# Attention over a graph: products of the identity ahead of PE's waits

## The chip, the cores and the metric

The kernel runs on one core of a Trainium2 chip. The metric is device time in microseconds of one execution. The kernel before takes 9172.81 us (median of 3 runs, 9167.3 to 9173.32).

In what follows PE is TensorE (PEld its weight loads), DVE is VectorE, ACT is ScalarE, POOL is GpSimd and SP is SyncE, which only issues DMAs here. L1100 is line 1100 of the kernel before.

## The reference

A graph has 6250 nodes with 64 features and 206250 edges. Two networks follow one another, each with a layer norm ahead of it and the input added behind it.

The first sends a message over each edge: two products with a SiLU each, summed by source node, and then a small network per node.

The second is attention in two layers, and the change is in it. For one layer:

```
h = (x @ W).reshape(n, heads, ch)
e = leaky_relu(sum(h * a_src)[src] + sum(h * a_dst)[dst])
alpha = softmax of e over the edges that share a dst
out[dst] = sum over these edges of h[src] * alpha
```

Layer 0 has 4 heads of 32 channels, layer 1 has one head of 64.

## The kernel before

The edges are kept in the order of their target node and cut into 452 groups of 512 edges (4 columns of 128). All edges of a group have their targets within one tile of 128 nodes. The edge network runs first: a stage that gives each edge a first product and writes it to memory (lines 926 to 955 on PE), then the stage with the messages (MLP, lines 957 to 1004). Each attention layer then goes once over all 452 groups.

Per attention layer the work is a pipeline written out by hand. Every engine runs the same loop over steps (`attention_pipeline`: 16 steps written out, then a loop with 8 steps in its body, then the rest written out). In step t an engine works on several groups at once: `of(k)` is the group t - k, and an engine's instructions stand in one fixed order. Semaphores tie the engines together, with counts worked out from the group's number. What each engine does in a step:

- SP loads the numbers of the edges' end nodes, 8 groups ahead at most.
- POOL issues four indirect DMAs (L690), each of which gathers 128 rows of the table of node values. A buffer of 8 groups holds the rows, so a gather waits for the messages (L1576) of the group 8 before it.
- PE turns the one-hot matrix of group t - 1 (L1072, four 128x128 transposes) and the gathered rows' codes (L1076, four more, after waiting for the gather). For group t - 5 it looks up the target's share and the new shift with 12 products of 2 to 8 columns (L1088), into bank 5; for that it waits for DVE's new shifts (`max_step`) and until DVE has read the bank for the group before (`logit_step`, whose last step is L1567). For group t - 7 it sums the messages (L1100, four float32 products of 132 columns in layer 0 and 65 in layer 1, each of them two records in the trace), into bank 6. For group t - 2 it shows the logit shares of all nodes in a tile's lanes (L1117, one product with 512 columns per head, 28 or 19 rows deep), into banks 0 to 3 in layer 0 and 0 or 1 in layer 1.
- DVE takes the maximum over L1117's banks (L1490 in layer 0, L1486 in layer 1), keeps a running shift per node in about ten small steps, works out the logits (L1556 to L1567), multiplies the rows with the weights (L1576), and adds up the sums (L1588, L1593). Once per loop round it loads 24 bucket numbers into registers; the instruction behind that is L1516.
- ACT makes the one-hot matrices (L829, L836), takes the exponentials (L820, L843), and copies PE's transposes out of the banks (L853, L855).

PE's order within a step is: turn (L1072, L1076), look up (L1088), sum (L1100), show (L1117).

Of the kernel before, what the change touches and what calls it, by code (L numbers as in the profile page):

```python
# [19 lines left out]
P = 128  # L20
# [7 lines left out]
U = 4  # L28
# [21 lines left out]
SLOTS = 8  # L50
MAX_STEPS, LOGIT_STEPS, SLOT_STEPS, OWN_STEPS = 10, 4, 7, 5
NO_GROUP = GROUPS + 1
Z_SPARE = (NO_GROUP + 1) * GE
Z_ROWS = Z_SPARE + SLOTS * GE
N_WEIGHTS = 19
# [119 lines left out]
def gnn_kernel(nc, x, ids_in, src_in, dst_next, rec_in, ew1, eb1, ew2, eb2, nw1, nb1, nw2, nb2,  # L175
               W1, a_src1, a_dst1, b1, W2, a_src2, a_dst2, b2, out):
    ctx = ExitStack()
    with ctx:
        def sb(name, shape, dt=F32):
            return ctx.enter_context(nc.sbuf_tensor(name, shape, dt))[tuple(slice(None) for _ in shape)]  # L180
# [27 lines left out]
        ident_b = sb("ident_b", [P, P], BF16)  # L208
# [159 lines left out]
        ps = [ps_all[:, 512 * n:512 * (n + 1)] for n in range(8)]  # L368
# [3 lines left out]
        def S(name):  # L372
            if name not in s:
                s[name] = sem(name)
            return s[name]
# [26 lines left out]
        def _(sp):  # L402
# [31 lines left out]
            with sp.Fori(0, NB) as t:  # L434
                to = sp.value_load(blank_at[0:1, bass.ds(t, 1)], min_val=0, max_val=NO_GROUP * GE)
                sp.dma_start(z_s[bass.ds(to, GE), :].rearrange("(p u) w -> p (u w)", u=U), blank.rearrange("p u w -> p (u w)")
# [45 lines left out]
            sp.wait_ge(S("slot_step"), SUPER * SLOT_STEPS)  # L482
            starts = Rounds(sp, mybir.EngineType.SP, first_row, NO_GROUP * GE, 0, SLOTS)

# [46 lines left out]
        def _(pool):  # L531
# [19 lines left out]
                      allow_small_or_imprecise_dtypes=True).then_inc(S("const1"), 1)  # L551
            pool.iota(spare, [[P, SLOTS * U]], base=Z_SPARE, channel_multiplier=1,
                      allow_small_or_imprecise_dtypes=True).then_inc(S("const1"), 1)
# [312 lines left out]
        def _(pe):  # L866
# [16 lines left out]
            for b in range(len(BATCHES) + 1):  # L883
# [6 lines left out]
                if b > 0:  # L890
# [3 lines left out]
                    for u, t in enumerate(BATCHES[b - 1]):  # L894
                        pe.matmul(ps[2 + (b - 1) % 2][:, u * F_HID:(u + 1) * F_HID], tile_t[0:F_IN, (b - 1) % 2, 0, u * P:(u + 1) * P],
                                  w_dst, start=True, stop=True)
                        mm = pe.matmul(ps[4][:, u * F_HID:(u + 1) * F_HID], tile_t[0:F_IN, (b - 1) % 2, 0, u * P:(u + 1) * P],
                                       w_src, start=True, stop=True)
# [9 lines left out]
            for k in range(3):  # L908
                mm = pe.matmul(ps[4 + k][:, 0:lone], gap_wide[0][0:NT - 1, :], reached[0:NT - 1, k * lone:(k + 1) * lone],
                               start=True, stop=True)  # L910
# [96 lines left out]
            for b in range(len(BATCHES) + 2):  # L1007
# [8 lines left out]
                if 0 < b <= len(BATCHES):  # L1016
                    c = b - 1
                    n = len(BATCHES[c]) * P
# [5 lines left out]
                if b > 1:  # L1024
# [4 lines left out]
                    for u, t in enumerate(BATCHES[c]):  # L1029
                        mm = pe.matmul(ps[6 + c % 2][:, u * F_IN:(u + 1) * F_IN], mid_t[:, c % 2, u * P:(u + 1) * P], w_out,  # L1030
                                       start=True, stop=True)
                    mm.then_inc(S("node_out"), 1)

            for n, (heads, ch) in enumerate(LAYERS):
                row, width = row_words(heads, ch), heads * ch
                k_in = F_IN if n == 0 else F_HID
                node_in = hs if n == 0 else acc[:, 0:NT * F_HID].rearrange("p (t f) -> p t f", t=NT)
                before = n * len(BATCHES)
                pe.wait_ge(S("gat_in"), n + 1)
                for b in range(len(BATCHES) + 1):  # L1040
                    if b < len(BATCHES):
                        if b > 1:
                            pe.wait_ge(S("gat_tt"), before + b - 1)
                        for u, t in enumerate(BATCHES[b]):
                            mm = pe.transpose(ps[b % 2][0:k_in, u * P:(u + 1) * P], node_in[:, t, :], ident)
                        mm.then_inc(S("gat_t"), 1)
                    if b > 0:
                        c = b - 1
                        pe.wait_ge(S("gat_tt"), before + b)
                        if c > 1:  # L1050
                            pe.wait_ge(S("gat_copied"), before + c - 1)
                        for u, t in enumerate(BATCHES[c]):
                            mm = pe.matmul(ps[2 + c % 2][:, u * width:(u + 1) * width], tile_t[0:k_in, c % 2, 0, u * P:(u + 1) * P],
                                           gat_w[n], start=True, stop=True)
                        mm.then_inc(S("gat_mm"), 1)

                step = CODE_WORDS + row
                pe.wait_ge(S("table_ready"), n + 1)
                pe.wait_ge(S("codes_in"), 1)

                def attend(of):


                    g = of(1)
                    if g is not None:
                        r = g.slot(SLOTS)
                        bank = ps[(4, 7)[g.slot(2)]].bitcast(BF16)
                        if g.back(2).exists():
                            pe.wait_ge(S("turned_copied"), g.back(2).done(2))
                        pe.wait_ge(S("a_hot_ready"), g.done())  # L1070
                        for u in range(U):
                            pe.transpose(bank[:, u * P:(u + 1) * P], a_hot[:, r, u, :], ident_b)  # L1072
                        pe.wait_ge(S("code_ready"), g.done(2))
                        pe.wait_ge(S(f"gathered_{r}"), g.uses(SLOTS, 16 * U))
                        for u in range(U):
                            mm = pe.transpose(bank[:, GE + u * P:GE + (u + 1) * P],  # L1076
                                              g_rows[:, r, u * step:u * step + P // 2].bitcast(BF16), ident_b)
                        mm.then_inc(S("turned"), 1)

                    g = of(5)  # L1080
                    if g is not None:
                        pe.wait_ge(S("max_step"), g.done(MAX_STEPS))
                        if g.back(1).exists():
                            pe.wait_ge(S("logit_step"), g.back(1).done(LOGIT_STEPS))
                        lk = look[:, g.slot(4), 0:6 * heads].rearrange("p (k w) -> p k w", k=3)
                        for u in range(U):
                            for part in range(3):
                                mm = pe.matmul(ps[5][:, u * 2 * heads:(u + 1) * 2 * heads], turned[:, g.slot(SLOTS), 0, u * P:(u + 1) * P],  # L1088
                                               lk[:, part, :], start=(part == 0), stop=(part == 2))
                        mm.then_inc(S("looked_up"), 1)  # L1090

                    g = of(7)
                    if g is not None:
                        out_w = width + heads
                        pe.wait_ge(S("a_hot_f_ready"), g.done())
                        pe.wait_ge(S("msg_ready"), g.done())
                        if g.back(1).exists():
                            pe.wait_ge(S("a_added"), g.back(1).done())
                        for u in range(U):
                            mm = pe.matmul(ps[6][:, 0:out_w], a_hot_f[:, g.slot(4), u, :], g_msg[:, g.slot(4), u * out_w:(u + 1) * out_w],  # L1100
                                           start=(u == 0), stop=(u == U - 1))
                        mm.then_inc(S("a_summed"), 1)

                    g = of(2)
                    if g is not None:
                        pe.wait_ge(S("turned_copied"), g.done(2))
                        for h in range(heads):
                            if heads > 1:  # L1110

                                if h % 2 == 0 and g.back(1).exists():
                                    pe.wait_ge(S(f"max_taken{h // 2}"), g.back(1).done())
                            elif g.back(2).exists():
                                pe.wait_ge(S("max_taken0"), g.back(2).done())
                            bank = ps[h] if heads > 1 else ps[g.slot(2)]
                            mm = pe.matmul(bank, picks[n][:, h, :], turned[0:CODE + 3 * heads, g.slot(SLOTS), 1, :], start=True, stop=True)  # L1117
                            if h % 2 == 1 or heads == 1:
                                mm.then_inc(S(f"shown{h // 2}"), 1)

                attention_pipeline(pe, 7, attend, n)

        @block.vector
        def _(dve):
# [79 lines left out]
            link(dve.scalar_tensor_tensor(blank_at[:, 0:NT], first_group[0:1, 0:NT], float(GE), total[1][0:1, 0:NT], ALU.mult, ALU.add))  # L1204
            link(dve.memset(blank_at[:, NT:NB], NO_GROUP * GE))
            dve.sem_inc(S("blanks_known"), 1)
# [83 lines left out]
            behind, number = start_f[:, 0:ROW_GROUPS], group_no[32:33, 0:ROW_GROUPS]  # L1290
            link(dve.tensor_scalar(behind, number, first_group[32:33, NT:NB], float(2 * NO_GROUP), ALU.is_ge, ALU.mult))
            link(dve.tensor_tensor(behind, behind, number, ALU.max))
            link(dve.tensor_scalar(first_row, behind, float(NO_GROUP), float(GE), ALU.min, ALU.mult))
            dve.sem_inc(S("chunks_ready"), 1)
# [364 lines left out]
```

## Time and profile before

| | |
|---|---|
| median of 3 runs | 9172.81 us |
| profiled execution | 9175.25 us |
| its span, first to last instruction | 9173.7 us |
| mean granted clock of TensorE | 0.703 |
| busy: PE, PEld, DVE, ACT, POOL | 77%, 60%, 66%, 53%, 69% |

The granted clock is given as a share of 2.4 GHz: 1.0 is that level, 0.5 is 1.2 GHz, and a mean in between is a mixture of the two. The first attention layer takes its steps from about 4350 to 6745 us, the second from about 6855 to 9153 us. Busy shares over the whole span mix stages with different limits, so the rows are given by stage. Matmuls are pipelined and their ends are modelled, so that the durations of neighbouring records overlap; the distance between their starts is the better price.

### The profile page before, as it was taken

The numbers are of one execution on the slowest core, as the hardware profiler recorded it, in microseconds if no ns is written. First come the engines' busy times: TensorE is split into PE (matmuls) and PEld (weight loads), VectorE is DVE, ScalarE is ACT, GpSimd is POOL, SyncE is SP. The second block draws the span as 40 slices with busy tenths as digits, with TensorE's granted clock in tenths as the row PEclk, the third lists the DMA queues.
The fourth block names the chain that finished last, engine by engine and source line by source line (L and its number), as shares of the span: only waits on it lengthen the run. The fifth ranks groups of instructions, "written<-read, shape, count | busy, mean of one in ns | idle before, by whom it ended". The sixth has DMA issues, their size and how long they took to land.

```text
span 9173.7 us, 232222 instructions
## 1 busy us (share of the span) xinstructions
PE 7037.3 (77%) x51014; PEld 5502.8 (60%) x51015; DVE 6077.1 (66%) x27239; ACT 4887.5 (53%) x11854; POOL 6338.1 (69%) x7563
## 2 busy tenths in 40 slices
PE   2466666666679999995999999999957777777776
PEld 2355555555568888883566666666635555555554
DVE  7777742222234444444999999999967776676766
ACT  4122233333335455552676767767637777777775
POOL 0377777777777777771777777777737777777775
PEclk9988888888889999996555555555555555555555
DMA  4222222222222222221222222222341111111114
GB/s 141 46 55 55 55 59 60 59 60 60 59 77 80 81 81 80 80 79 25 55 55 54 55 54 54 54 54 55 53 27 28 28 28 28 28 28 28 28 28 27
DMA packets 990523, 491.42 MB, mean 54 GB/s; under 512 B 830665, under 2 KB 841468, under 8 KB 990140
## 3 DMA queue, kind: packets, MB, share of 16 engines
q0 software_dynamic: 168832, 302.29, 15.1%
q1 hardware_dynamic: 701756, 169.41, 10.0%
q10 hardware_dynamic: 119840, 18.68, 1.2%
q8 instruction: 31, 0.51, 0.0%
q14 instruction: 64, 0.52, 0.0%
HBM read 356.46 MB, written 151.48 MB: 55 GB/s over the span
## 4 chain that ended last, share of the span: by engine, by line
PE 24%; issue 24%; POOL 24%; DVE 17%; DMA 6%; DVEq 2%; ACT 1%; POOLq 1%; SPq 0%; ACTq 0%
POOL z_s L640 18%; POOL arena L690 6%; DMA arena<-table,arena 5%; PE ps_all L965 5%; PE ps_all L975 4%; PE ps_all L1100 3%; PE ps_all L992 3%; PE ps_all L989 2%; DVE shift L1531 2%; DVE arena L1535 2%; DVE arena L1490 2%; PE ps_all L1076 1%; DVE arena L1576 1%; PE ps_all L1001 1%; PE ps_all L977 1%
## 5 line engine op out<-in xcount | busy, mean ns | idle before, releaser
L690 POOL DMA_INDIRECT arena<-table,arena x3616 | 3479.3, 962 | 1497.8 <-issue 983.5
L640 POOL DMA_INDIRECT z_s<-arena x1660 | 1758.1, 1059 | 852.4 <-issue 504.2
L1100 PE MATMUL ps_all<-arena 128*128 128x132 f32 (+1 forms) x7232 | 1805.1, 428 | 1.8 <-DVE acc L1593 1.8
L1100 PEld LDWEIGHTS ps_all<-arena 128*128 128x128 f32 x7232 | 1603.0, 324 | 2.6 <-issue 2.6
L829 ACT ACTIVATE arena<-lanes_b,arena 128x128 bf16<-128x128 bf16 x3616 | 1147.3, 387 | 416.7 <-DVE arena L1464 388.5
L1490 DVE TENSOR_REDUCE arena<-ps_all 128x2 f32<-128x1024 f32 x904 | 1096.8, 1213 | 18.3 <-PE ps_all L1117 18.3
L1117 PE MATMUL ps_all<-arena,pick 28*128 28x512 bf16 (+1 forms) x2260 | 1072.1, 591 | 1.8 <-DVE arena L1490 1.8
L1076 PE MATMUL ps_all<-ident_b,arena 128*128 128x128 bf16 x3616 | 537.6, 301 | 651.1 <-DMA arena<-table,arena 445.9
L745 ACT ACTIVATE arena<-ps_all 18x512 f32<-18x512 f32 x415 | 243.6, 587 | 1379.9 <-PE ps_all L952 1376.4
L853 ACT ACTIVATE arena<-ps_all 28x512 bf16<-28x512 bf16 (+1 forms) x904 | 523.4, 579 | 720.1 <-PE ps_all L1076 720.1
L1386 DVE TENSOR_TENSOR arena<-lanes,arena 128x512 f32<-128x512 f32 x452 | 325.4, 720 | 758.4 <-PE ps_all L965 758.4
L950 PE MATMUL ps_all<-ident_b,arena 128*128 128x128 bf16 x1660 | 189.3, 246 | 829.0 <-DVE arena L1334 827.3
L1076 PEld LDWEIGHTS ps_all<-ident_b,arena 128*128 128x128 bf16 x3616 | 353.1, 135 | 768.6 <-DVE arena L1477 403.0
L1341 DVE CAST arena<-arena 128x4 f32<-128x4 int32 x415 | 73.2, 176 | 1042.7 <-DMA z_s<-arena 1042.6
L1072 PEld LDWEIGHTS ps_all<-ident_b,arena 128*128 128x128 bf16 x3616 | 301.8, 127 | 649.4 <-issue 642.7
L950 PEld LDWEIGHTS ps_all<-ident_b,arena 128*128 128x128 bf16 x1660 | 109.6, 107 | 909.0 <-DVE arena L1334 769.5
L1072 PE MATMUL ps_all<-ident_b,arena 128*128 128x128 bf16 x3616 | 533.9, 301 | 102.9 <-ACT arena L836 102.9
L935 PE MATMUL ps_all<-w_edge,arena 128*128 128x128 f32 x3320 | 602.3, 340 | 9.3 <-issue 9.2
L836 ACT ACTIVATE arena<-arena 128x512 bf16<-128x512 bf16 x904 | 568.9, 629 | 30.9 <-ACT arena L829 0.4
L1088 PE MATMUL ps_all<-arena 128*128 128x8 bf16 (+1 forms) x10848 | 446.7, 169 | 179.0 <-DVE arena L1567 173.1
L935 PEld LDWEIGHTS ps_all<-w_edge,arena 128*128 128x128 f32 x3320 | 542.6, 247 | 66.6 <-issue 43.0
L1088 PEld LDWEIGHTS ps_all<-arena 128*128 128x128 bf16 x10848 | 426.7, 108 | 232.9 <-DVE arena L1567 193.0
(260 smaller groups left out, 16049.3 us busy)
## 6 DMA issues: line engine op xcount, KB each, us to landing
arena<-z_s SPq DMA_DIRECT2D x452, 264.0 KB, 2.7
arena<-table,arena POOLq DMA_INDIRECT x3616
arena<-rec_d SPq DMA_DIRECT2D x1660, 10.0 KB
z_s<-arena POOLq DMA_INDIRECT x1660
rec_d<-in_rec ACTq DMA_DIRECT2D x1, 16160.0 KB, 58.2
arena<-ids_d SPq DMA_DIRECT2D x904, 4.0 KB
arena<-pos_d ACTq DMA_DIRECT2D x830, 0.5 KB
arena<-pos_d SPq DMA_DIRECT2D x830, 0.5 KB
```

Of the source, the lines that this page charges most:

```text
L640: pool.indirect_dma_start(z_s, bass.IndirectOffsetOnAxis(ap=slot[:, g.slot(SLOTS), u:u + 1], axis=0), z_out[:, g.slot(SLOTS), u, :], None) ...
L690: pool.indirect_dma_start(g_rows[:, r, u * step + CODE_WORDS:(u + 1) * step], None, tables[n], bass.IndirectOffsetOnAxis(ap=ids[:, r, 0, u ...
L829: act.activation(lane_gap[:, g.slot(2), u, :], lanes_b, ACT.Square, bias=neg_lane[:, g.slot(4), u:u + 1]).then_inc(S("lane_gap_ready"), 1)
L836: act.activation(a_hot[:, g.slot(SLOTS)], lane_gap[:, g.slot(2)], ACT.Relu, scale=-1.0, bias=1.0).then_inc(S("a_hot_ready"), 1)
L853: act.activation(turned[0:CODE + 3 * heads, g.slot(SLOTS), 1, :], bank[0:CODE + 3 * heads, GE:2 * GE], ACT.Copy).then_inc(S("turned_copied ...
L935: pe.matmul(ps[2 + r][:, u * P:(u + 1) * P], x_t[:, g.slot(4), u * P:(u + 1) * P], w_edge, start=(u == 0), stop=False, skip_group_check=True)
L1072: pe.transpose(bank[:, u * P:(u + 1) * P], a_hot[:, r, u, :], ident_b)
L1076: mm = pe.transpose(bank[:, GE + u * P:GE + (u + 1) * P], g_rows[:, r, u * step:u * step + P // 2].bitcast(BF16), ident_b)
L1088: mm = pe.matmul(ps[5][:, u * 2 * heads:(u + 1) * 2 * heads], turned[:, g.slot(SLOTS), 0, u * P:(u + 1) * P], lk[:, part, :], start=(part ...
L1100: mm = pe.matmul(ps[6][:, 0:out_w], a_hot_f[:, g.slot(4), u, :], g_msg[:, g.slot(4), u * out_w:(u + 1) * out_w], start=(u == 0), stop=(u = ...
L1117: mm = pe.matmul(bank, picks[n][:, h, :], turned[0:CODE + 3 * heads, g.slot(SLOTS), 1, :], start=True, stop=True)
L1490: dve.tensor_reduce(part_max[:, g.slot(4), 2 * pair:2 * pair + 2], ps_all[:, pair * 1024:(pair + 1) * 1024].rearrange("p (h e) -> p h e", ...
```

## The change

A helper `fill` is added to PE's part of the attention. It issues FILL[n] products, 1 in layer 0 and 2 in layer 1: the weights are the bf16 identity, the moving operand is the same identity read four times over (128x512), and the result goes to the bank that the next product will overwrite (its first product there starts a new sum). Nobody reads what a fill has written. It is called at four places of a step: ahead of the wait for the one-hot matrix (L1072), ahead of the wait for the new shifts (L1088), ahead of the waits for the messages (L1100), and ahead of the first product of L1117. So that a fill doesn't write into a bank that is still being read, the waits for the bank are moved ahead of it at two places: `logit_step` now comes before `max_step`, and `a_added` before `a_hot_f_ready` and `msg_ready`.

```diff
+FILL = (1, 2)
...
+                def fill(bank):
+
+                    for _ in range(FILL[n]):
+                        pe.matmul(bank.rearrange("p (u f) -> p u f", u=U), ident_b, ident_b.unsqueeze(1).broadcast_to([P, U, P]),
+                                  start=True, stop=True)
...
                             pe.wait_ge(S("turned_copied"), g.back(2).done(2))
+                        fill(ps[(4, 7)[g.slot(2)]])
                         pe.wait_ge(S("a_hot_ready"), g.done())
...
-                        pe.wait_ge(S("max_step"), g.done(MAX_STEPS))
                         if g.back(1).exists():
                             pe.wait_ge(S("logit_step"), g.back(1).done(LOGIT_STEPS))
+                        fill(ps[5])
+                        pe.wait_ge(S("max_step"), g.done(MAX_STEPS))
...
+                        if g.back(1).exists():
+                            pe.wait_ge(S("a_added"), g.back(1).done())
+                        fill(ps[6])
                         pe.wait_ge(S("a_hot_f_ready"), g.done())
                         pe.wait_ge(S("msg_ready"), g.done())
-                        if g.back(1).exists():
-                            pe.wait_ge(S("a_added"), g.back(1).done())
...
                             bank = ps[h] if heads > 1 else ps[g.slot(2)]
+                            if h == 0:
+                                fill(bank)
                             mm = pe.matmul(bank, picks[n][:, h, :], turned[0:CODE + 3 * heads, g.slot(SLOTS), 1, :], start=True, stop=True)
```

## Rows read from the trace of the kernel before

**Rows 1.** The page: busy us and share of each engine; clock in 40 slices.

```profile
PE   7037.3 (77%) x51014; PEld 5502.8 (60%) x51015; DVE 6077.1 (66%) x27239; ACT 4887.5 (53%) x11854; POOL 6338.1 (69%) x7563
...
PEclk9988888888889999996555555555555555555555
```

**Rows 2.** Busy time by stretch: first edge stage, MLP, layer 0, layer 1.

```profile
core 0: us, PE busy (x) PEld busy (x) DVE busy (x) ACT busy (x) POOL busy (x), PEclk, DMA share, GB/s
400.00:1850.00 1450.00, 902.17 (x6329) 795.72 (x6328) 819.57 (x2814) 438.21 (x791) 1131.49 (x1046) 0.84 0.27 57
...
2480.00:4040.00 1560.00, 1481.17 (x12225) 1283.22 (x12225) 682.79 (x1418) 740.15 (x1320) 1130.58 (x2224) 0.97 0.29 79
4400.00:6600.00 2200.00, 2034.29 (x13345) 1344.91 (x13344) 2118.86 (x10015) 1539.05 (x4171) 1613.46 (x1671) 0.55 0.26 55
6850.00:9050.00 2200.00, 1637.66 (x12599) 1289.03 (x12599) 1539.95 (x10001) 1558.25 (x4349) 1669.20 (x1742) 0.50 0.20 28
```

**Rows 3.** Groups by line, 4400 to 6600: busy us, mean ns | idle before, releasers.

```profile
L690 POOL DMA_INDIRECT arena<-table,arena x1671 | 1613.9, 966 | 586.6 <-issue 516.8 <-DVE arena L1576 61.6 <-PE ps_all L1076 8.2
L1490 DVE TENSOR_REDUCE arena<-ps_all 128x2 f32<-128x1024 f32 x834 | 1011.7, 1213 | 0.0
```

**Rows 4.** Waits, 4400 to 6600: us in total, times, longest us.

```profile
DVE arena L1516 <- issue: 72.2, 52, 1.5
```

**Rows 5.** Groups by line, 6900 to 9050.

```profile
L690 POOL DMA_INDIRECT arena<-table,arena x1702 | 1631.3, 958 | 518.9 <-issue 398.2 <-DVE arena L1576 120.7
...
L1076 PE MATMUL ps_all<-ident_b,arena 128*128 128x128 bf16 x1700 | 252.2, 303 | 544.0 <-DMA arena<-table,arena 349.7 <-DVE arena L1477 185.3 <-DVE arena L1475 9.0
```

**Rows 6.** Gathers (L690) in windows of 50 us: POOL busy (count), PEclk, DMA.

```profile
5200.00:5250.00 50.00, 36.79 (x39) 0.50 0.26 55
...
5700.00:5750.00 50.00, 36.13 (x38) 0.62 0.26 54
...
6000.00:6050.00 50.00, 37.74 (x40) 0.64 0.28 57
```

**Rows 7.** PE in order of time, layer 0: start us, duration us, what.

```profile
5482.12 0.51 PE L1088 MATMUL ps_all<-arena 128*128 128x8 bf16 x12
5482.48 2.11 PE L1100 MATMUL ps_all<-arena 128*128 128x132 f32 x8
5484.52 1.88 PE L1117 MATMUL ps_all<-arena,pick 28*128 28x512 bf16 x4
5486.34 0.61 PE L1072 MATMUL ps_all<-ident_b,arena 128*128 128x128 bf16 x4
...
5487.24 0.46 PE L1088 MATMUL ps_all<-arena 128*128 128x8 bf16 x12
```

**Rows 8.** PE in order of time, layer 0, around a stretch at 2.4 GHz.

```profile
4556.86 1.03 PE L1117 MATMUL ps_all<-arena,pick 28*128 28x512 bf16 x4
4557.83 0.40 PE L1072 MATMUL ps_all<-ident_b,arena 128*128 128x128 bf16 x4
4558.06 0.39 PE L1076 MATMUL ps_all<-ident_b,arena 128*128 128x128 bf16 x4
4559.65 0.44 PE L1088 MATMUL ps_all<-arena 128*128 128x8 bf16 x12 [1.20 <-DVE arena L1567]
4559.95 1.92 PE L1100 MATMUL ps_all<-arena 128*128 128x132 f32 x8
```

**Rows 9.** Busy time by stretch, layer 0: ahead of that step, and in it.

```profile
4461.00:4556.00 95.00, 91.32 (x578) 60.33 (x577) 91.81 (x435) 67.00 (x182) 69.83 (x73) 0.50 0.27 54
4557.00:4560.00 3.00, 1.80 (x25) 1.02 (x23) 3.00 (x20) 1.88 (x6) 2.10 (x3) 1.00 0.19 47
```

**Rows 10.** PE in order of time, layer 1.

```profile
8002.98 0.61 PE L1076 MATMUL ps_all<-ident_b,arena 128*128 128x128 bf16 x4 [1.24 <-DMA arena<-table,arena]
...
8006.16 0.61 PE L1072 MATMUL ps_all<-ident_b,arena 128*128 128x128 bf16 x4
8008.14 0.59 PE L1076 MATMUL ps_all<-ident_b,arena 128*128 128x128 bf16 x4 [1.38 <-DMA arena<-table,arena]
```

**Rows 11.** Chain of waits at the end of layer 1: start us, us, what.

```profile
9148.68 1.95 PE ps_all L1100 x8
```

## The prediction

> **What bounds the kernel now.** I read the page's busy shares and clock line first [rows 1], then the four large stages one by one [rows 2], then the groups and waits of the two attention stages [rows 3 to 5], short windows of gathers [rows 6], and single steps of PE [rows 7 to 10]. The reader is to see that PE heads the busy shares (77%) and that its granted clock falls from 0.8 to 1.0 in the first half to about 0.5 in the second half, where the change is made. That makes PE look like the bound. Stage by stage it isn't.
>
> Layer 0 (4400 to 6600): 1671 gathers are 417.75 groups in 2200 us, 5.27 us each. DVE is busy 2118.9 us of 2200 [rows 2], and 72.2 us of the idle rest stands before L1516, by "issue": DVE loading its bucket numbers once in eight groups, 52 times, 1.4 us each [rows 4]. Its largest group, L1490, reads what PE has just written and has no idle time before it [rows 3]. POOL needs 0.966 us per gather and a gap of at least 0.305 (the mean of layer 1, below), 5.08 us per group if nothing holds it; its idle time over that floor is 586.6 - 1671 x 0.305 = 77 us [rows 3].
>
> Layer 1 (6900 to 9050): 1702 gathers are 425.5 groups in 2150 us, 5.05 us each. POOL's price is 0.958 + 0.305 = 1.263 us per gather (518.9 us idle in 1702), 5.05 us per group [rows 5]. So this stage goes at POOL's own pace, and PE stands idle before L1076, 544 us of 2150, mostly for gathered rows.
>
> Does PE's clock bear on a step of layer 0? Windows with more of the clock have no more gathers: 40 at 0.64, 38 at 0.62, 39 at 0.50 [rows 6]. In the step at 4556.86 PE ran L1117 to L1076 in half the usual time and then stood 1.20 us for DVE's L1567 [rows 8]: what the clock gave went into a wait for DVE.
>
> **The change part by part.** A fill is one bf16 product of 128x512 with its own weight load. Per group there are four places; the first layer issues one at each (4 x 452 = 1808), the second two (8 x 452 = 3616), 5424 in all.
>
> *One fill.* The nearest row is L1117, four products with 512 columns: start to start it takes 5486.34 - 5484.52 = 1.82 us at the lower level, 0.455 each with its weights [rows 7], and 4557.83 - 4556.86 = 0.97 us at 2.4 GHz, 0.24 each [rows 8]. So a fill costs PE 0.24 to 0.455 us. It can cost less than nothing only through the clock, which is priced next.
>
> *One step of PE without idle time.* Layer 0 at the lower level: from L1088 to the next L1088 5487.24 - 5482.12 = 5.12 us, already full [rows 7]; with four fills 5.12 + 1.82 = 6.9 us. At 2.4 GHz: L1117 0.97, L1072 0.23, L1076 about 0.23, L1088 0.30 [rows 8], L1100 half of 2.04 [rows 7], together 2.75; with four fills 3.7 us. Layer 1 at the lower level: L1076 to the end of L1072, 8002.98 to 8006.77, 3.8 us [rows 10]; with eight fills 7.4. At 2.4 GHz half of 3.8, and eight fills of 0.24: 3.8 us. Against a step of 5.05 both layers fit easily at 2.4 GHz and in neither at 1.2.
>
> *Do the fills raise the clock, and for how long?* The rows bound it. Where PE has full work of plain products, the MLP stage (1481 of 1560 us busy), the clock is 0.97; in the stage ahead of it, 62% busy, 0.84 [rows 2]. Layer 0 held 0.50 for 95 us with PE 91.3 us busy, and got 2.4 GHz in short stretches such as 4557 to 4560, where PE was 60% busy [rows 9], and lost it again. So a long row at 0.50 does not come from idle time alone: a fifth of layer 0's step is L1072 and L1076 (transposes, 0.9 us), and L1117 uses 28 of 128 rows. With fills, the run from the fill ahead of L1088 to the one ahead of the next L1072 is over 6 us of products at the lower level. I take it that the clock rises within a step or two, and that PE, then busy 73 to 75% (3.7 or 3.8 of 5.05 us), keeps it like a stage between these two: 0.85 to 1.0 in layer 1 and 0.8 to 0.95 in layer 0.
>
> Only lost PE time beyond a limit costs. With a share f of the time at the lower level the steps last 5.05 us as long as (1-f)/3.7 + f/6.9 is at least 1/5.05, so f up to 0.57 in layer 0 (clock 0.72); and (1-f)/3.8 + f/7.4, f up to 0.51 in layer 1 (clock 0.74). I take both to stay above.
>
> The Trainium skill ("TensorE: Matmul & The Clock Gate", section "Why this matters for your kernels") has it that the clock is lost over idle gaps between bursts of matmuls, so with PE's longest pause near 1 us it would stay at 2.4 GHz once won. The trace differs: the step at 4556.86 has only 1.20 us of pause and the clock was lost. By the rule both layers would show 1.0, by the row less; as long as the limits above hold, the sum is the same by either.
>
> *Where a fill stands in PE's order.* All four stand behind the wait for their bank. For L1088 that wait (logit_step, DVE's L1567) moves ahead of the one on max_step and is the one that ends last [rows 8], so its fill starts when L1088 could have; the fill ahead of L1117 has no wait behind it; a_added moves ahead of two waits of the same instruction. So a fill is mostly not under the wait that it stands by; it comes out of PE's slack, 5.05 - 3.7 = 1.3 us. Queued behind it are L1088, L1100 and L1117. DVE needs the first pair of L1117 one step (5.05 us) after the L1567 that let PE go; PE takes 0.24 + 0.30 + 0.24 + 1.02 + 0.24 + 0.49 = 2.5 us, and at the lower level 0.455 + 0.36 + 0.455 + 2.04 + 0.455 + 0.91 = 4.7 us. Even a single slow step doesn't make DVE late; a row of them does, by 1.8 us a step (layer 0) and 2.3 (layer 1).
>
> *What comes back.* In the steps: nothing, since DVE and POOL keep their work; PE's wait for L1567 or for gathered rows takes up the rest. At the ends of both layers PE is on the chain: L1100 at 1.95 us a step in the last steps [rows 11], some six steps per layer. At 2.4 GHz each gives 1 us and takes one or two fills back, 0.25 to 0.5; at the lower level it takes 0.45 to 0.9 more. Bounds -6 to +10 us over both layers; I take -3, since the clock is likely to be won when the drain begins.
>
> *Sum.* Profiled execution 9175.25 us (span 9173.7 and 1.5 around it), 2.4 above the median 9172.8. Steps 0, ends -3: 9172 for an execution like the profiled one, 9170 beside the median.
>
> **Rivals.**
>
> A. *The clock toggles and PE becomes the bound (slower).* For it: PE has no spare time at the lower level, the fills add 36% to a layer 0 step and nearly double one of layer 1, and the clock was lost at once in layer 0. Against: MLP has 0.97 over 1560 us. It decides below a clock of 0.72 to 0.74. With layer 1 at a mean of 0.65 (f = 0.7) its step is 1/(0.3/3.8 + 0.7/7.4) = 5.76 us: 0.7 x 452 = +320; near the limit +20 to +150. Typical time 9300. A smaller form: the clock holds, but slow steps around DVE's loads come in rows, 56 times up to 1 us: 9195 to 9230.
>
> B. *The fills don't raise the clock.* Then 6.9 and 7.4 us a step: 452 x (1.6 + 2.35) = +1785, 10950. Against it: PE would be full of plain products, as in MLP.
>
> C. *PE is a bound of layer 0 after all (faster).* For it: PE 2034 of 2200 us busy, and a step at the lower level without a gap [rows 7]. The Trainium skill ("Trainium Kernel Development and Optimization", section "Performance Expectations") warns that matmul busy time misleads and that weight loads are the better measure; PEld stands at 1345 of 2200, which speaks against C. Against it in the rows: DVE without idle time and the windows of gathers [rows 6]. The most it can give is POOL's idle time over the floor, 77 us in the window, 83 for all 452 groups: 9090; half of it 9130.
>
> **How the numbers follow.** Forecast 0.61, own range 9155 to 9188. A 0.22 (a third of it in the small form), B 0.03, C 0.14. A measurement can tell 0.2% (18 us) from no change. Faster 0.14, same 0.61, slower 0.25. The range takes in half of C and the small form and the edge of A: 9135 to 9250.
>
> **What would show it.** Right: PEclk above 0.8 in layers 0 and 1, L1100 and L1117 at about half their mean, L690 still at 5.05 us a group in layer 1 and near 5.27 in layer 0, DVE still over 95% busy in layer 0, and PE's idle time ended by L1567, as well as by gathered rows in layer 1. Wrong: a clock below 0.72, DVE idle before L1490 or L1486 for PE's L1117, POOL gaps over 0.305 us in layer 1 (A, B); or DVE's step below 5.05 us (C).

## The result and the profile after

The kernel after takes 9184.29 us, median of 20 runs (9173.56 to 9197.63), beside 9170.26 us for the kernel before on the same chip (20 runs, 9166.43 to 9176.62): ratio 1.0016, 14 us slower (here and below a ratio has its 95% interval behind it, [1.0009, 1.0022] for this one). The forecast was no change, 9170 us. The profiled execution took 9184.42 us with a span of 9182.8, 9.1 more than the span of before.

Lines in the kernel after: L690 is L691, L1072 is L1080, L1076 is L1084, L1088 is L1097, L1100 is L1110, L1117 is L1129; DVE's L1490 is L1502, L1516 is L1528, L1567 is L1579, L1576 is L1588, L1593 is L1605. The fill is L1065.

The page of after: busy shares, clock by slice, and the fill's group.

```profile
PE 6947.2 (76%) x56438; PEld 5119.9 (56%) x56439; DVE 6058.9 (66%) x27239; ACT 4893.6 (53%) x11854; POOL 6328.6 (69%) x7563
...
PEclk9988888888889999996888888888869999999998
...
L1065 PE MATMUL ps_all<-ident_b 128*128 128x512 bf16 x5424 | 1907.2, 406 | 449.5 <-DVE arena L1579 385.5
```

PE has 5424 instructions more and is busy 90 us less than before [rows 1]: in the second half of the span most slices have 0.8 or more of the clock instead of about 0.5. All the same the kernel is slower. Stretches of after, layer 0 and layer 1, beside [rows 2]:

```profile
4400.00:6600.00 2200.00, 1836.99 (x14994) 1162.12 (x14993) 2113.72 (x9990) 1540.19 (x4161) 1611.34 (x1666) 0.84 0.26 54
6850.00:9050.00 2200.00, 1706.24 (x16090) 1079.56 (x16088) 1524.95 (x10011) 1562.57 (x4358) 1667.55 (x1748) 0.99 0.20 28
```

The clock is 0.84 and 0.99. In the same 2200 us layer 0 gets 1666 gathers instead of 1671 and layer 1 1748 instead of 1742. So layer 0 lost time, layer 1 did not. Groups of after by line, first two of 4400 to 6600, the third of 6900 to 9050, beside [rows 3, 5]:

```profile
L691 POOL DMA_INDIRECT arena<-table,arena x1666 | 1611.3, 967 | 588.8 <-issue 471.3 <-DVE arena L1588 65.1 <-PE ps_all L1084 52.4
L1502 DVE TENSOR_REDUCE arena<-ps_all 128x2 f32<-128x1024 f32 x833 | 1010.7, 1213 | 5.7 <-PE ps_all L1129 5.3
...
L691 POOL DMA_INDIRECT arena<-table,arena x1708 | 1630.4, 955 | 520.6 <-issue 503.5 <-DVE arena L1588 17.1
```

Waits of after, 4400 to 6600 (us in total, times, longest us):

```profile
PE ps_all L1065 <- DVE arena L1579: 360.3, 257, 3.2
...
DVE arena L1528 <- issue: 70.7, 51, 1.4
...
DVE arena L1502 <- PE ps_all L1129: 5.3, 14, 0.7
```

The last row is the new one: before, DVE's maximum had no idle time at all in this stretch [rows 3]. Now it waits for PE's L1129, 14 times. One such place, PE of after in order of time (the bracket is the idle time before, and what ended it):

```profile
4822.41 1.03 PE L1129 MATMUL ps_all<-arena,pick 28*128 28x512 bf16 x4
...
4827.27 0.61 PE L1065 MATMUL ps_all<-ident_b 128*128 128x512 bf16 x1 [3.05 <-DVE arena L1579]
4827.67 0.51 PE L1097 MATMUL ps_all<-arena 128*128 128x8 bf16 x12
4828.04 0.59 PE L1065 MATMUL ps_all<-ident_b 128*128 128x512 bf16 x1
4828.42 1.97 PE L1110 MATMUL ps_all<-arena 128*128 128x132 f32 x8
4830.18 0.63 PE L1065 MATMUL ps_all<-ident_b 128*128 128x512 bf16 x1
4830.75 1.88 PE L1129 MATMUL ps_all<-arena,pick 28*128 28x512 bf16 x4
...
4834.24 0.50 PE L1097 MATMUL ps_all<-arena 128*128 128x8 bf16 x12
...
4837.12 1.03 PE L1129 MATMUL ps_all<-arena,pick 28*128 28x512 bf16 x4
...
4840.70 1.03 PE L1129 MATMUL ps_all<-arena,pick 28*128 28x512 bf16 x4
```

DVE of after in the same place:

```profile
4825.00 0.16 DVE L1528 TENSOR_SCALAR arena<-dst_parts 128x12 bf16 x1 [1.40 <-issue]
...
4829.65 0.68 DVE L1588 TENSOR_TENSOR arena<-arena 128x512 f32<-128x512 f32 x1
...
4834.55 0.68 DVE L1588 TENSOR_TENSOR arena<-arena 128x512 f32<-128x512 f32 x1
...
4837.76 1.22 DVE L1502 TENSOR_REDUCE arena<-ps_all 128x2 f32<-128x1024 f32 x1 [0.39 <-PE ps_all L1129]
...
4840.29 0.68 DVE L1588 TENSOR_TENSOR arena<-arena 128x512 f32<-128x512 f32 x1
```

DVE loads its bucket numbers (1.40 us by "issue"). PE has finished and stands 3.05 us for L1579. After that pause it runs at the lower level: L1129 takes 1.88 instead of 1.03 us, and L1097 comes 6.57 us after the last one. DVE's steps are L1588 to L1588: 4.90 us, and then 5.74, because PE has fallen behind. By 4837 the clock is back: from one L1129 to the next PE, still behind and without a wait, takes 3.58 us (4837.12 to 4840.70).

I counted such steps from the starts of L1588, groups 16 to 432 of layer 0: every step over 5.25 us in which DVE doesn't load its bucket numbers (the load, from here on) is a late one, and what it has over 5.0 is its excess. After: 20 late steps, excess 10.8 us, most of it two steps behind the load. Before: none. The idle time above, 5.3 us, counts only from the end of the record ahead. Start to start, the first L1502 of the 20 late steps comes 9.6 us later in all than in other steps, and L1605, which waits for PE's L1110, 0.9: nearly all of the excess is DVE's waiting for PE. Between the two profiled spans, layer 0 is 8.2 us longer, layer 1 with its end some 2 us shorter, and the start some 2 shorter. The stretch between the layers is 5.8 longer: layer 1's node products (L1045, L1046 in after) take 18.4 and 24.2 us. Those kernels of the experiments that leave this stretch alone had 18.3 to 25.3, and the one with the moved waits and no fill 24.1, so I don't count it to the change.

### The profile page after: what moved, and what is told of

The parts are those of the page before. It is cut to its first block, busy times and chain, and to the rows that moved or that the text cites. A ratio compares the mean times of both kernels' runs of the same rounds, so it can differ in the third digit from the quotient of the medians.

```text
span 9182.8 us, 242888 instructions
## 1 busy us (share of the span) xinstructions
PE 6947.2 (76%) x56438; PEld 5119.9 (56%) x56439; DVE 6058.9 (66%) x27239; ACT 4893.6 (53%) x11854; POOL 6328.6 (69%) x7563
## 4 chain that ended last, share of the span: by engine, by line
POOL 29%; issue 25%; PE 22%; DVE 16%; DMA 3%; DVEq 3%; POOLq 1%; SPq 0%; ACT 0%; ACTq 0%
POOL z_s L641 18%; POOL arena L691 11%; PE ps_all L966 5%; PE ps_all L976 4%; PE ps_all L993 3%; DMA arena<-table,arena 2%; PE ps_all L990 2%; DVE arena L1502 2%; PE ps_all L1065 2%; DVE shift L1543 1%; DVE arena L1547 1%; PE ps_all L1110 1%; PE ps_all L1002 1%; PE ps_all L978 1%; DVEq L387 1%
## 5 line engine op out<-in xcount | busy, mean ns | idle before, releaser
L691 POOL DMA_INDIRECT arena<-table,arena x3616 | 3474.9, 961 | 1511.4 <-issue 1041.9
L1065 PE MATMUL ps_all<-ident_b 128*128 128x512 bf16 x5424 | 1907.2, 406 | 449.5 <-DVE arena L1579 385.5
L1110 PEld LDWEIGHTS ps_all<-arena 128*128 128x128 f32 x7232 | 1116.8, 220 | 92.7 <-issue 3.9
L1502 DVE TENSOR_REDUCE arena<-ps_all 128x2 f32<-128x1024 f32 x904 | 1096.9, 1214 | 24.0 <-PE ps_all L1129 23.5
L1110 PE MATMUL ps_all<-arena 128*128 128x132 f32 (+1 forms) x7232 | 1100.2, 303 | 0.0
L1065 PEld LDWEIGHTS ps_all<-ident_b 128*128 128x128 bf16 x5424 | 460.1, 104 | 817.4 <-DVE arena L1579 434.1
L951 PE MATMUL ps_all<-ident_b,arena 128*128 128x128 bf16 x1660 | 189.3, 246 | 824.3 <-DVE arena L1346 824.0
L1084 PE MATMUL ps_all<-ident_b,arena 128*128 128x128 bf16 x3616 | 367.2, 226 | 550.5 <-DMA arena<-table,arena 541.0
L1129 PE MATMUL ps_all<-arena,pick 28*128 28x512 bf16 (+1 forms) x2260 | 707.6, 412 | 0.0
L951 PEld LDWEIGHTS ps_all<-ident_b,arena 128*128 128x128 bf16 x1660 | 109.4, 107 | 905.0 <-DVE arena L1346 756.8
L936 PE MATMUL ps_all<-w_edge,arena 128*128 128x128 f32 x3320 | 602.3, 340 | 10.8 <-issue 9.4
L1084 PEld LDWEIGHTS ps_all<-ident_b,arena 128*128 128x128 bf16 x3616 | 238.0, 101 | 623.8 <-DVE arena L1489 366.2
L772 ACT ACTIVATE arena<-ps_all 128x512 f32<-128x512 f32 x452 | 269.9, 597 | 539.7 <-PE ps_all L978 539.7
L862 ACT ACTIVATE arena<-arena 128x512 f32<-128x512 bf16 x904 | 553.7, 612 | 0.0
```

The costliest lines, as they stand in the source:

```text
L691: pool.indirect_dma_start(g_rows[:, r, u * step + CODE_WORDS:(u + 1) * step], None, tables[n], bass.IndirectOffsetOnAxis(ap=ids[:, r, 0, u ...
L862: act.activation(a_hot_f[:, g.slot(4)], a_hot[:, g.slot(SLOTS)], ACT.Copy).then_inc(S("a_hot_f_ready"), 1)
L936: pe.matmul(ps[2 + r][:, u * P:(u + 1) * P], x_t[:, g.slot(4), u * P:(u + 1) * P], w_edge, start=(u == 0), stop=False, skip_group_check=True)
L1065: pe.matmul(bank.rearrange("p (u f) -> p u f", u=U), ident_b, ident_b.unsqueeze(1).broadcast_to([P, U, P]), start=True, stop=True)
L1084: mm = pe.transpose(bank[:, GE + u * P:GE + (u + 1) * P], g_rows[:, r, u * step:u * step + P // 2].bitcast(BF16), ident_b)
L1502: dve.tensor_reduce(part_max[:, g.slot(4), 2 * pair:2 * pair + 2], ps_all[:, pair * 1024:(pair + 1) * 1024].rearrange("p (h e) -> p h e", ...
```

## Experiments

**Waits and layers apart.** The first four ran on one chip, where the kernel before took 9148.71 us. Only the moved waits:

```diff
-FILL = (1, 2)
+FILL = (0, 0)
```

> The two waits for a bank are moved as in the changed kernel, but no fill is issued (FILL = (0, 0)). Theory T (the 14 us come from three places: in layer 0 the clock falls after DVE's register load, PE then needs 6.6 us a step with its fills and DVE waits for L1129, +6 to +8; in front of layer 1 the node products run at the lower level for longer, +6; in the last steps of the layers fills stand on the chain, +3 to +6): 9170, within 6 us of the kernel before. Rival R1 (the order of the waits costs): +5 us or more, and PE idle before L1110 for an earlier wait.

Measured 9147.65 us, 1.0000 [0.9991, 1.0009], clock 0.703 over the span: the moved waits cost nothing.

Fills in one layer each:

```diff
-FILL = (1, 2)
+FILL = (1, 0)    # layer 0 alone
+FILL = (0, 2)    # layer 1 alone
```

> Fills in layer 0 alone (FILL = (1, 0)). T: layer 0 as in the changed kernel, +6 to +9 with 10 to 20 steps in which DVE waits for PE, the stretch between the layers +0 to +6, layer 1 as before: 9178 to 9186. Rival R2 (a fill costs at the ends only, in steps that are written out): half of the 14 us, and steps 16 to 434 of layer 0 unchanged within 2 us.

> Fills in layer 1 alone (FILL = (0, 2)). T: layer 0 as before, layer 1 within 5 us (its end +3, its steps 0 to -6), 9166 to 9175. Rival R3 (the products as such disturb the other engines, a little in every step): layer 1 holds two thirds of them, so +9 of the 14 us stay and its steps are 0.02 us longer.

Layer 0 alone: 9163.83 us, 1.0015 [1.0006, 1.0024]. Layer 1 alone: 9150.71 us, 1.0001 [0.9992, 1.0010]. The slowdown is layer 0's. Stretches, first layer 0 of the kernel with fills there, then layer 1 of the other:

```profile
4400.00:6600.00 2200.00, 1838.01 (x15157) 1156.62 (x15155) 2117.02 (x10106) 1558.30 (x4210) 1651.89 (x1685) 0.86 0.26 55
```

```profile
6850.00:9050.00 2200.00, 1701.71 (x16064) 1079.57 (x16065) 1520.30 (x9990) 1556.50 (x4342) 1665.83 (x1747) 0.99 0.21 28
```

Layer 0 alone has 14 late steps, excess 9.0 us, the moved waits alone none. Its other steps were 0.02 to 0.08 us longer than with the moved waits alone, about as much again; on the other chips the steps that aren't late show less or nothing of it, and I leave it open. In layer 1 the steps took 2.5 us less in all and the last ones, behind the loop, 6.8 more.

Fills in the loop's body only, not in the steps ahead of it and behind it:

```diff
-                    for _ in range(FILL[n]):
+                    for _ in range(FILL[n] if g.i is not None else 0):
```

> Fills in both layers, but only in the loop body: none in the 16 steps at the start and the steps at the end that are written out. T: the loop steps of layer 0 keep their +6 to +8, the ends cost nothing: 9174 to 9182. R2: 9170, since the ends are without fills.

Measured 9157.69 us, 1.0009 [1.0000, 1.0018]. 18 late steps, excess 11.8 us; layer 1's last steps now cost nothing (-0.3). So most of the excess is in the loop of layer 0, and the steps outside it carry a few us at most (the intervals of this kernel and of layer 0 alone overlap).

**Place and number of the fills.** The next four ran on another chip (before: 9167.23 us). All four fills of layer 0 at one place, none in layer 1:

```diff
+FILL = (4, 0)    # ahead of L1072 only; the other three calls of fill() are gone
```

> Layer 0 alone has fills, the same four per step, but all at one place, ahead of L1072, so that none stands between DVE's L1567 and L1117 (those ahead of L1088, L1100 and L1117 are left out). Theory T (slower because, while the clock is low, the fills between L1567 and L1117 make L1117 late for DVE's L1490 in 10 to 15 steps): the late steps vanish, layer 0 within 4 us of the kernel before, 0 to +5 in all. Rival R4 (PE's whole step of 6.6 us at the lower level is what makes DVE late, wherever the fills stand): +10 to +16, the same 10 to 15 late steps.

Measured 9230.25 us, 1.0068 [1.0054, 1.0082]. My first finer theory, that a fill costs by the place where it delays DVE (between L1567 and L1117), falls: away from that place it costs four times as much. The rival theory, that PE's whole step at the lower level makes DVE late wherever the fills stand, has the direction, but its +10 to +16 us fall far short of +63. PE of this kernel in order of time (L1125 is L1117 of before), and then a stretch of it:

```profile
4817.35 1.89 PE L1065 MATMUL ps_all<-ident_b 128*128 128x512 bf16 x4
...
4824.10 1.89 PE L1065 MATMUL ps_all<-ident_b 128*128 128x512 bf16 x4
...
4829.04 1.88 PE L1125 MATMUL ps_all<-arena,pick 28*128 28x512 bf16 x4
```

```profile
4813.00:4850.00 37.00, 37.00 (x212) 22.14 (x210) 28.98 (x136) 20.45 (x57) 21.95 (x24) 0.54 0.21 45
```

PE is full, 37.00 of 37 us, at the lower level, and its step is 4824.10 - 4817.35 = 6.75 us. DVE goes at PE's pace: 51 late steps, excess 70.5 us. The mean clock of layer 0 is 0.84, the same as in after. What differs is how long a stretch at the lower level lasts: most are short here too, but nine last 34 to 48 us, and none is over 14 in after. The same number of products, and another spread over the step, gave another time until the clock came back; why is not settled.

Two fills at each place of layer 0, none in layer 1:

```diff
+FILL = (2, 0)
```

> Layer 0 alone has fills, two at each place. PE's step is 4.6 us at 2.4 GHz and 8.4 us at the lower level. T with unchanged losses of the clock: each late step is 2 us later, +25 to +40. T with a clock that the denser PE keeps (0.95 or more in layer 0): few late steps, 0 to +6. R3 (a fill disturbs the other engines in every step): twice the 15 us, +30, with late steps spread evenly.

Measured 9179.24 us, 1.0016 [1.0007, 1.0025]. Stretch and wait of this kernel:

```profile
4400.00:6600.00 2200.00, 1985.70 (x16669) 1174.91 (x16670) 2110.82 (x10004) 1543.73 (x4169) 1612.70 (x1667) 0.96 0.26 54
```

```profile
DVE arena L1502 <- PE ps_all L1129: 9.5, 13, 1.0
```

The clock is 0.96, with 174 us at the lower level instead of 686, and yet 13 late steps, excess 13.9 us: fewer slow stretches, each dearer. The +12 us lie between what was expected for a clock that holds (0 to +6) and for one that is lost as often as in after (+25 to +40).

Layer 1's fills as 128x128 transposes, layer 0's left out (a single execution):

```diff
-    pe.matmul(bank.rearrange(...), ident_b, ident_b.unsqueeze(1).broadcast_to([P, U, P]), ...)
+    for u in range(U): pe.transpose(bank[...], ident_b, ident_b)
```

> Layer 1 alone has fills, and each is four 128x128 transposes of the identity in place of one product of 512 columns: the same columns, but in PE's transposing mode. If any use of PE raises the clock: 0.99 in layer 1, as with the products, and the time of the kernel before. If only products do: clock near 0.5, PE full at 7.4 us a step, +900 to +1100 us.

Measured 9172.08 us beside 9167.23. Layer 1 of this kernel:

```profile
6850.00:9050.00 2200.00, 1756.54 (x26567) 1544.71 (x26565) 1510.60 (x10021) 1562.93 (x4358) 1668.08 (x1747) 1.00 0.20 28
```

The clock is 1.00. So that a fifth of PE's step is transposes does not explain the low clock of before. One execution can't tell the 5 us in time from nothing.

**The row where PE is the bound.** No fills in the steps. Instead 90 and 85 identity products ahead of the wait (gat_in) for the nodes' rows of the two layers:

```diff
+                if n > 0:
+                    pe.wait_ge(S("logit_step"), n * GROUPS * LOGIT_STEPS)
+                for _ in range(WARM[n]):    # WARM = (90, 85)
+                    pe.matmul(ps[5].rearrange(...), ident_b, ident_b.unsqueeze(1).broadcast_to([P, U, P]), start=True, stop=True)
                 pe.wait_ge(S("gat_in"), n + 1)
```

> The kernel before, with no fill in the steps; instead 90 products of the identity in front of the first layer's node products (ahead of the wait for gat_in) and 85 in front of the second's, where PE stands idle for about 20 us. The node products L1045 and L1053 then run at 2.4 GHz from the start: 36 us of layer 0's go to about 20, 18 to 24 of layer 1's to about 14: -16 to -25 us. Rival: copies by ACT and DVE set their pace, 0 to -5 us.

Measured 9145.84 us, 0.9977 [0.9968, 0.9986]: faster than both. PE at layer 0's node products, first here (L1043 is the row; L1051 and L1059 are L1045 and L1053 of before), then in the kernel before:

```profile
4195.77 19.59 PE L1043 MATMUL ps_all<-ident_b 128*128 128x512 bf16 x90
4219.20 0.63 PE L1051 MATMUL ps_all<-ident,hs 128*64 128x128 f32 x4
4219.76 1.16 PE L1059 MATMUL ps_all<-gat_w,tile_t 64*128 64x128 f32 x8
```

```profile
4226.94 1.06 PE L1045 MATMUL ps_all<-ident,hs 128*64 128x128 f32 x4
4227.93 2.07 PE L1053 MATMUL ps_all<-gat_w,tile_t 64*128 64x128 f32 x8
```

Here PE and ACT hand tiles to each other with nothing beside, the chain goes through PE, and the products take half: 20 instead of 36 us for layer 0's. The 19.59 us of products lie in a wait for DVE's normalisation.

**The lost clock at the load.** The last three on a third chip (before: 9177.56 us). Fills in layer 0 as in after, none in layer 1; first none in the three steps of eight at and behind the load, then seven more in the step with the load:

```diff
-    for _ in range(FILL[n]):                # k: step in the unrolled eight
+    for _ in range(0 if g.i is not None and k in (0, 1, 2) else FILL[n]):
+    for _ in range(FILL[n] * (8 if g.i is not None and k == 0 and stage == 1 else 1)):
```

> Layer 0 alone, one fill at each place, but none in the three of eight steps of PE that go with DVE's register load and the two after it (iterations 0, 1 and 2 of the unrolled eight). Layer 1 has none. Theory R4 (DVE is late only where PE with fills, 6.6 us a step, runs two or more steps in a row at the lower clock level, and that level comes with DVE's load): without fills PE needs 5.1 us there, so the late steps two after the load (7 to 5 us of excess in after and in the kernel with layer 0's fills alone) go; a few may move one or two steps on, where the fills begin again. Late excess 0 to 4 us instead of 9, time ratio 1.0000 to 1.0008. Clock lower in the three steps (0.5 to 0.7), 0.8 or more in the others. Rival R5 (any fill makes the other engines slower or breaks the row of loads, wherever it stands): the excess falls only with the number of fills, by three eighths, ratio 1.0010 to 1.0015.

> Layer 0 alone, one fill at each place, and seven more in one step of eight: ahead of the first transposes of the step in which DVE loads its registers, where PE stands about 2 us longer than in others. Layer 1 has none. Theory R4 with the loss at the load: PE has 2.75 + 11 x 0.24 = 5.4 us of work at 2.4 GHz in a step of 7.05 us instead of 3.7, so the clock is lost there less often: mean clock of layer 0 from 0.85 to 0.9 to 0.97, fewer late steps than 14 to 20, excess 0 to 5 us, ratio 1.0000 to 1.0010. Rival R6 (the loss comes from elsewhere, and where the clock is low eleven fills in one step cost 11 x 0.455 = 5 us of PE): 5.12 + 5 = 10.1 us of PE in a step of 7.05, the late steps last longer, excess over 15 us, ratio 1.002 or more.

Times: 9182.27 us, 1.0006 [0.9997, 1.0015], and 9183.56 us, 1.0006 [0.9997, 1.0015]. These intervals overlap that of layer 0's fills alone, so the times by themselves don't separate the theories. The traces do. Waits of the first and of the second, 4400 to 6600:

```profile
DVE arena L1502 <- PE ps_all L1129: 1.0, 1, 1.0
```

```profile
DVE arena L1502 <- PE ps_all L1129: 2.5, 5, 0.7
```

Mean granted clock of DVE's steps, by the step's place behind the load (52 rounds of eight), and the late steps, worked out from the starts of L1588 and the records of the clock (the kernels ran on different chips; the last three have no fills in layer 1):

| kernel | load | +1 | +2 | +3 | +4 | +5 | +6 | +7 | late steps, excess us |
|---|---|---|---|---|---|---|---|---|---|
| before | 0.53 | 0.50 | 0.58 | 0.57 | 0.52 | 0.53 | 0.57 | 0.60 | 0, 0 |
| after | 0.77 | 0.69 | 0.86 | 0.92 | 0.93 | 0.86 | 0.86 | 0.89 | 20, 10.8 |
| two fills a place | 0.89 | 0.85 | 0.99 | 1.00 | 1.00 | 1.00 | 1.00 | 1.00 | 13, 13.9 |
| none near the load | 0.73 | 0.50 | 0.51 | 0.63 | 0.93 | 0.99 | 0.96 | 0.82 | 5, 2.9 |
| seven more at the load | 0.96 | 0.95 | 0.88 | 0.89 | 0.89 | 0.87 | 0.89 | 0.88 | 5, 3.5 |

Without fills near the load the clock there is as low as before the change (0.50), and no step at +1 to +3 is late: PE without fills needs 5.12 us [rows 7]. With fills through the pause the clock is kept, and no step there is late either. The excess, 9.0 to 11.8 us in the three traces with one fill at each place (after, layer 0 alone, the loop only), falls to 2.9 us where the fills were fewer by three eighths, and to 3.5 where they were more: it does not go with their number. It is the lower level and the fills together that make DVE late, and they meet mostly at the load.

The row of products with layer 1's fills in the loop besides:

```diff
+FILL = (0, 2)    # only in the loop's body
+WARM = (90, 85)
```

> The row of identity products ahead of the node products of both layers (the version that was faster than both), with the two fills at each place of layer 1's loop besides, none in layer 0. Theory: layer 1 goes at POOL's pace, so its fills give -3 to +1 us; the rows of products give what they gave alone, ratio 0.9977. Together 0.9973 to 0.9979. Rival R7 (the clock that is up at the end of layer 1's loop helps the last steps and what follows it): -6 us more, ratio 0.9970 or less. Rival R8 (the fills cost as they do in layer 0): 0.9985 or more.

Measured 9153.17 us, 0.9976 [0.9966, 0.9986]: what the row of products gave alone. Layer 1 has 1745 gathers in its 2200 us at a clock of 0.99; it pays nothing and costs nothing.

## Why the prediction was wrong

*Which stage is bound by what: right.* Layer 1 goes at POOL's pace, 0.955 us a gather at a clock of 0.99 and 0.958 at 0.50 [rows 5]. Layer 0 is DVE's: busy 2113.72 of 2200 us.

*Price of a fill and of PE's step: right.* Forecast 3.7 us a step at 2.4 GHz and 6.9 at the lower level in layer 0; the trace has 3.58 and 6.57, a little less at both.

*The clock: right in size, wrong in its reason, and so in part by luck.* Forecast 0.8 to 0.95 and 0.85 to 1.0, measured 0.84 and 0.99. The reason given, that transposes hold the clock down, fell with the fills made of transposes; the other one, L1117's 28 of 128 rows, no run tested. By the rule of the Trainium skill weighed there ("TensorE: Matmul & The Clock Gate", section "Why this matters for your kernels") the clock is lost over idle gaps. The losses at the load, behind a pause of 3.05 us, agree with it; and in layer 1 of after PE's waits for gathered rows are at most 1.4 us and the clock stays at 0.99. Two things do not follow from it. The kernel with seven more at the load has no pause of PE over 1.6 us in groups 16 to 432 of layer 0, and the clock is lost there 107 times, mostly for a few us. And the kernel with the fills at one place has a full PE for 37 us without a gap, at 0.54.

The pauses themselves were misread: "PE's longest pause near 1 us". The trace of before has one of 3.2 us in layer 0 (4400 to 6600):

```profile
PE ps_all L1088 <- DVE arena L1567: 161.0, 131, 3.2
```

There the longest ones stand at the load. A step with a load lasts 7.03 us in before, so the prediction's own 3.7 us for PE's step leaves a pause of 3.3 us in each of them; its sum had no term for that.

*The step that failed: "Steps 0".* It set the lost PE time against a limit of the mean: up to f = 0.57 at the lower level should have cost nothing, "only lost PE time beyond a limit costs". Layer 0 had f = 0.32 (clock 0.84), far inside it, and still paid. The mean does not decide; the length of a stretch does. PE's slack against DVE covers about one slow step ("a row of them does"). The lower level took 686 us of groups 16 to 432 in after, mostly in short pieces, but 24 of its 135 stretches lasted 10 to 14 us, one and a half to two steps of 6.57. All 20 late steps begin within 17 of these 24, and none in a shorter stretch. The prediction had this as the small form of its rival A, "56 times up to 1 us", 9195 to 9230. The place and the size of one were right, 0.3 to 1.0 us; the number was 20, since in most rounds the clock came back sooner. That gives 10.8 us, most of the 14, and the loop without the last steps shows as much (11.8); with layer 0's fills alone, on that other chip, it was 9.0 of 15.

*Ends -3: wrong in sign, small.* In the last four steps of layer 1 the clock had been lost again, and the fills stood on the chain that ended last. From the chain of after, beside [rows 11] (L1605 is where DVE adds up the sums):

```profile
9156.56 1.03 PE ps_all L1065 x2
9157.59 1.61 PE ps_all L1110 x8
9159.23 0.24 DVE acc L1605
```

The two fills ahead of L1110 stand on the chain with 1.03 us, and L1110 is at the lower level, as it was before: nothing comes back for them. The traces show up to 6.8 us for this where fills run to the end, and -0.3 where they stop with the loop; the times can't tell it from nothing.

*Rivals B and C: out.* The clock rose, and PE at 0.84 to 0.96 left layer 0's median step without a load at 5.03 us, beside 5.04 before.

What stays open: why the spread of the same four products over the step sets how soon the clock returns, why the clock is lost in layer 0 where no pause is over 1.6 us and holds in layer 1 with pauses up to 1.4, and about 3 of the 14 us.

## What to carry to other kernels

A faster clock is worth something only where PE is on the chain: identity products gave 21 us ahead of the node products, and cost 14 inside steps that wait for DVE. Where an engine has slack only at one of two speeds, ask how long a stretch at the low speed lasts and whether the slack covers that stretch; a mean hides it. Work that is to keep an engine going is best tried in its longest pause, here the register load of another engine: seven more fills there cut the excess to 3.5 us, about a third. That kernel kept its other fills and was no faster than before (1.0006); none had fills in the pause alone.

## What the runs showed of the hardware that was not expected

PE can be busy 37.00 of 37 us at a granted clock of 0.54. With the same four 128x512 products a step, stretches at the lower level last at most 14 us where the products are spread over the step, and up to 48 us where they are issued together. Transposes alone, as fills, took layer 1 from 0.50 to 1.00.
